# A fused graph-attention and attention layer on one core: score masks moved from TensorE to VectorE, output rows written a turn later

### Which function is being tuned?

```
# layer 0: graph attention with 4 heads of 256, then one of 256
e    = f1[:, None] + f2[None, :]              # per head and graph, 128 x 128
e    = where(adj > 0, leaky_relu(e, 0.01), -1e9)
h    = elu(softmax(e) @ Wh)                   # heads side by side: 1024 features
out  = elu(softmax(masked leaky(f1' + f2')) @ (h @ W_out))
y    = layernorm(relu(out @ w1 + b1) @ w2 + b2 + out) * gamma + beta
x1   = layernorm(x + y)
# layer 1: masked attention with 8 heads of 32
a    = softmax(where(adj == 0, -inf, q @ k.T / sqrt(32))) @ v
out  = layernorm(x1 + a @ Wo.T + bo)
```

### Which lines change?

- The mask matmuls of add_scores_0, add_scores_1 and add2_scores go. VectorE adds the mask after the leaky maximum, one 128-column block at a time, with the operation that stage C uses: it adds the mask, negates, and leaves the minimum, which is minus the maximum. It takes the place of a tensor_reduce. The exponentials then read with scale -1.
- gat2_high and gat2_low, until now at the end of a turn, come at the start of the next, between the two leaky steps of stage A.
- The low part of graph 1's heads (gat_low_1) is made by GpSimd, behind xb.
- On VectorE, y2 stands behind hid_low; the product h_t moves from bank b7 to b6.
- ScalarE writes the output rows one turn later (a new lag O of 6), behind the two slope steps of stage A; one more turn is added at the end.

```diff
...
 EPS = 1e-5
-LAGS = {"X": 0, "A": 1, "B": 2, "D": 3, "C": 4, "E": 5}
+LAGS = {"X": 0, "A": 1, "B": 2, "D": 3, "C": 4, "E": 5, "O": 6}
 LOW = 32
...
     ("proj", "b7", "E", "y2_ready"), ("qk_scores_0", "d0", "C", "qk_exp_0"), ("qk_scores_1", "d1", "C", "qk_exp_1"),
-    ("ffn1", "b4", "D", "hid_high"), ("wh2_0", "b5", "B", "wh2_ready_0"), ("h_t", "b7", "D", "h_t_ready"),
+    ("ffn1", "b4", "D", "hid_high"), ("wh2_0", "b5", "B", "wh2_ready_0"), ("h_t", "b6", "D", "h_t_ready"),
     ("ffn2", "b4", "D", "y_ready"), ("wh2_1", "b7", "B", "wh2_ready_1"), ("wh_0", "d0", "A", "wh_ready_0"),
...
         qk_pt = sb("qk_pt", [P, RT, OB, G, P])
-        gap = sb("gap", [P, 2])
+        gap = sb("gap", [P, 5])
         qk_sum = sb("qk_sum", [P, RT, OB * G])
...
                         "gat2_ready gat2_low qk_rec_ready_0 qk_rec_ready_1 qk_norm_0 qk_norm_1 "
-                        "gat_ready_0 gat_ready_1 gat_high_1 gat_low_1 mha_t_low y2_ready y2_stats y2_mv")
+                        "gat_ready_0 gat_ready_1 gat_high_1 mha_t_low y2_ready y2_stats y2_mv")
 
         pool_done = sems("xb_ready vare_ready rstd_ready vare1_ready rstd1_ready vare2_ready rstd2_ready "
-                         "shift2_ready minus_mean2 x1b_ready h_ready gat_low_0")
+                         "shift2_ready minus_mean2 x1b_ready h_ready gat_low_0 gat_low_1")
         gat_high = [act_done["gat_high_0"], dve_done["gat_high_1"]]
-        gat_low = [pool_done["gat_low_0"], dve_done["gat_low_1"]]
+        gat_low = [pool_done["gat_low_0"], pool_done["gat_low_1"]]
         x_landed = [ctx.enter_context(nc.semaphore(f"x_landed_{i}")) for i in range(2)]
...
                     one(Count(FULL + u, 2, turn))
-            for i in range(NG, NG + LAGS["E"]):
+            for i in range(NG, NG + LAGS["O"]):
                 one(Count(i))
...
                     sp.dma_start(x_res[:, par], x_groups[:, g["B"].value()]).then_inc(xres_landed[par], 16)
-                if "E" in live:
-                    par = g["E"].base % 2
-                    sp.wait_ge(act_done["out_ready"], g["E"].plus(1).value())
-                    sp.dma_start(out_groups[:, g["E"].value()], out_s[:, par]).then_inc(stored[par], 16)
+                if "O" in live:
+                    par = g["O"].base % 2
+                    sp.wait_ge(act_done["out_ready"], g["O"].plus(1).value())
+                    sp.dma_start(out_groups[:, g["O"].value()], out_s[:, par]).then_inc(stored[par], 16)
 
...
                         by_graph = ps[:].rearrange("p (h b m) -> p b h m", h=2, b=G)
-                        pe.matmul(ps[:], ident_b[:], mask4[:].rearrange("p a n -> p (a n)"), start=True, stop=True)
                         for b in range(G):
                             pe.matmul(by_graph[:, b], f_t[:, b, :], pick_r[:, 2 * hp:2 * hp + 2, :],
-                                      start=False, stop=False, skip_group_check=True)
+                                      start=(b == 0), stop=False, skip_group_check=True)
                         for h in range(2):
...
                     pe.wait_ge(dve_done["f2_t_ready"], n_b)
-                    pe.matmul(ps[:, 0:G * P], ident_b[:], mask4[:, 0:G, :].rearrange("p a n -> p (a n)"),
-                              start=True, stop=True)
                     pe.matmul(ps[:, 0:G * P], pick2_r[:, 1, :], f2_t[:].rearrange("p b n -> p (b n)"),
-                              start=False, stop=True, skip_group_check=True).then_inc(pe_done["add2_scores_done"], 1)
+                              start=True, stop=True).then_inc(pe_done["add2_scores_done"], 1)
                 if C:
...
             def body(g, live, it):
-                X, A, B, D, C, E = [stage in live for stage in "XABDCE"]
-                n_x, n_a, n_b, n_d, n_c, n_e = [g[stage].plus(1).value() for stage in "XABDCE"]
+                X, A, B, D, C, O = [stage in live for stage in "XABDCO"]
+                n_x, n_a, n_b, n_d, n_c, n_o = [g[stage].plus(1).value() for stage in "XABDCO"]
                 if it.first(3):
                     act.wait_ge(prepared["b1_ready"], 1)
-                if A:
-                    for hp in range(HA // 2):
-                        act.wait_ge(pe_done[f"add_scores_done_{hp}"], n_a)
-                        act.activation(flat(add_p[:, 2 * hp:2 * hp + 2], "h b m"), at(f"add_scores_{hp}")[:], ACT.Copy,
-                                       scale=SLOPE).then_inc(act_done[f"slope_{hp}"], 1)
+                def slope(hp):
+                    act.wait_ge(pe_done[f"add_scores_done_{hp}"], n_a)
+                    act.activation(flat(add_p[:, 2 * hp:2 * hp + 2], "h b m"), at(f"add_scores_{hp}")[:], ACT.Copy,
+                                   scale=SLOPE).then_inc(act_done[f"slope_{hp}"], 1)
+
+                if A:
+                    slope(0)
+                if D:
+                    act.wait_ge(dve_done["gat2_ready"], n_d)
+                    act.activation(gat2_gp[0][:], gat2_g, ACT.Copy).then_inc(act_done["gat2_high"], 1)
+                if A:
+                    slope(1)
+                if O:
+                    par = g["O"].base % 2
+                    act.wait_ge(pool_done["shift2_ready"], n_o)
+                    if g["O"].base >= 2:
+                        act.wait_ge(stored[par], g["O"].half().times(16).value())
+                    for b in range(G):
+                        a = act.activation(out_s[:, par, b], y2[:, par, b], ACT.Identity, bias=shift2[:, b:b + 1],
+                                           scale=rstd2[:, b:b + 1])
+                    a.then_inc(act_done["out_ready"], 1)
 
...
                         t = add_p[:, j // G, j % G, :]
-                        a = act.activation(t, t, ACT.Exp, bias=add_max[:, j:j + 1], accum_out=add_sum[:, j:j + 1])
+                        a = act.activation(t, t, ACT.Exp, bias=add_max[:, j:j + 1], scale=-1.0,
+                                           accum_out=add_sum[:, j:j + 1])
                     a.then_inc(act_done[f"add_exp_{hp}"], 1)
...
                         .then_inc(act_done["v_ready"], 1)
-                if E:
-                    par = g["E"].base % 2
-                    act.wait_ge(pool_done["shift2_ready"], n_e)
-                    if g["E"].base >= 2:
-                        act.wait_ge(stored[par], g["E"].half().times(16).value())
-                    for b in range(G):
-                        a = act.activation(out_s[:, par, b], y2[:, par, b], ACT.Identity, bias=shift2[:, b:b + 1],
-                                           scale=rstd2[:, b:b + 1])
-                    a.then_inc(act_done["out_ready"], 1)
                 if D:
...
                     for b in range(G):
-                        a = act.activation(add2_p[:, b], add2_p[:, b], ACT.Exp, bias=add2_max[:, b:b + 1],
+                        a = act.activation(add2_p[:, b], add2_p[:, b], ACT.Exp, bias=add2_max[:, b:b + 1], scale=-1.0,
                                            accum_out=add2_sum[:, b:b + 1])
...
                                    bias=-1.0).then_inc(act_done["gat2_exp"], 1)
-                if B:
-                    act.wait_ge(dve_done["gat2_ready"], n_b)
-                    act.activation(gat2_gp[0][:], gat2_g, ACT.Copy).then_inc(act_done["gat2_high"], 1)
 
...
             def body(g, live, it):
-                A, D, C, E = ("A" in live), ("D" in live), ("C" in live), ("E" in live)
-                n_a, n_d, n_c, n_e = [g[stage].plus(1).value() for stage in "ADCE"]
+                A, B, D, E = [stage in live for stage in "ABDE"]
+                n_a, n_b, n_d, n_e = [g[stage].plus(1).value() for stage in "ABDE"]
                 if it.first(2):
...
                     p.then_inc(pool_done["xb_ready"], 1)
+                if B:
+                    pool.wait_ge(dve_done["gat_high_1"], n_b)
+                    pool.tensor_tensor(flat(gat_gp[1][:, 1], "k n"), gat_g[:, 1, :], flat(gat_gp[0][:, 1], "k n").bitcast(F32),
+                                       ALU.subtract).then_inc(pool_done["gat_low_1"], 1)
+                if D:
                     pool.wait_ge(act_done["h_t_ready"], n_d)
...
                     dve.wait_ge(prepared["b1_ready"], 1)
-                if A:
-                    for hp in range(HA // 2):
-                        dve.wait_ge(act_done[f"slope_{hp}"], n_a)
-                        p2 = flat(add_p[:, 2 * hp:2 * hp + 2], "h b m")
-                        dve.tensor_tensor(p2, at(f"add_scores_{hp}")[:], p2, ALU.max)\
-                            .then_inc(dve_done[f"leaky_{hp}"], 1)
-                        dve.wait_ge(dve_done[f"leaky_{hp}"], n_a)
-                        dve.tensor_reduce(add_max[:, hp * HA // 2 * G:(hp + 1) * HA // 2 * G],
-                                          add_p[:, 2 * hp:2 * hp + 2].rearrange("p h b m -> p (h b) m"), AX, ALU.max,
-                                          negate=True).then_inc(dve_done[f"add_max_{hp}"], 1)
+
+                def leaky_max(hp):
+                    dve.wait_ge(act_done[f"slope_{hp}"], n_a)
```

(42 more changed lines are left out.)

### What did one profiled run look like?

How to read it: one execution, slowest core, us unless ns; L and a number is a source line. 1 busy time by engine, 2 the same in 40 slices (tenths; PEclk the granted TensorE clock), 3 DMA queues, 4 the chain that set the end, 5 groups by cost and what they waited for, 6 DMA issues and landing times.

```text
span 1155.4 us, 27130 instructions
## 1 busy us (share of the span) xinstructions
PE 1096.5 (95%) x9688; PEld 1017.0 (88%) x9688; DVE 908.4 (79%) x2735; ACT 889.1 (77%) x2733; POOL 387.1 (34%) x496
## 2 busy tenths in 40 slices
PE   6889999999999999999999999999999999999874
PEld 5778999999999999999999999999999999999763
DVE  2557788888888888888888888888888888888753
ACT  4457778878887887888788788877877887788654
POOL 1333234232333433233343333334323233342321
PEclk9999999999999999999999999999999999999987
DMA  8000010000000000000000000000000000000000
GB/s 266 20 19 20 1 29 29 29 1 29 28 27 27 27 27 4 23 27 27 27 27 27 12 15 27 27 27 27 27 23 4 27 27 27 27 18 20 10 11 18
DMA packets 27874, 32.34 MB, mean 28 GB/s; under 512 B 2694, under 2 KB 23434, under 8 KB 27578
## 3 DMA queue, kind: packets, MB, share of 16 engines
q1 hardware_dynamic: 27184, 31.47, 8.8%
q10 hardware_dynamic: 650, 0.34, 0.1%
HBM read 23.41 MB, written 8.39 MB: 28 GB/s over the span
## 4 chain that ended last, share of the span: by engine, by line
PE 42%; DVE 38%; issue 7%; ACT 7%; POOL 5%; DMA 0%; DVEq 0%; POOLq 0%; ACTq 0%
PE b L383 17%; PE d L560 7%; DVE d L978 5%; PE d L383 5%; DVE stats L935 3%; PE b L646 3%; PE b L625 3%; DVE add_p L965 3%; DVE qk_max L978 3%; DVE qk_p L1013 3%; POOL rstd L858 2%; DVE add_p L1032 2%; DVE gat_gp_low L996 2%; DVE add_max L968 2%; ACT out_s L770 2%
## 5 line engine op out<-in xcount | busy, mean ns | idle before, releaser
L708 ACT ACTIVATE qk_p<-d,qk_max 128x128 f32<-128x128 f32 x512 | 179.3, 411 | 3.4 <-DVE qk_max L978 3.4
L879 POOL TENSOR_TENSOR h_res<-h_res,b_r 128x256 f32<-128x256 f32 x64 | 46.8, 752 | 305.2 <-ACT h_res L699 305.2
L383 PE MATMUL b<-wo_w_high,gat_gp_high 128*128 128x258 f32 x512 | 145.0, 283 | 2.5 <-DVE add_p L965 2.5
L856 POOL TENSOR_TENSOR vare<-mv,eps 128x2 f32<-128x2 f32 x96 | 62.2, 648 | 252.3 <-DVE mv L942 252.3
L383 PE MATMUL b<-wo_w_high,gat_gp_low 128*128 128x258 f32 x512 | 144.2, 282 | 0.0
L383 PE MATMUL b<-wo_w_low,gat_gp_high 128*128 128x258 f32 x512 | 144.1, 282 | 0.0
L718 ACT ACTIVATE wh<-d 128x1024 f32<-128x1024 f32 x64 | 65.7, 1027 | 93.1 <-PE d L383 93.1
L904 POOL TENSOR_TENSOR gat_gp_low<-gat_g,gat_gp_high 128x1024 fp32r<-128x1024 f32 x32 | 77.1, 2409 | 170.9 <-ACT gat_gp_high L803 170.9
L978 DVE CUSTOM_DVE_ANT_0 d<-d,mask 128x128 f32<-128x128 f32 x512 | 130.5, 331 | 2.0 <-issue 2.0
L560 PE MATMUL d<-add_pt,wh 128*128 128x128 f32 x1024 | 128.0, 278 | 3.2 <-ACT wh L718 3.2
L708 ACT ACTIVATION_READ_ACCUMULATOR qk_p<-d,qk_max 128x1 f32 x512 | 128.8, 252 | 0.0
(11 more groups left out here) (182 smaller groups left out, 3574.5 us busy)
## 6 DMA issues: line engine op xcount, KB each, us to landing
x_in<-in_xT SPq DMA_DIRECT2D x32, 256.0 KB, 3.1
x_res<-in_x SPq DMA_DIRECT2D x32, 256.0 KB, 3.2
out_x<-out_s SPq DMA_DIRECT2D x32, 256.0 KB, 2.2
gat_g<-in_W_headsT SPq DMA_DIRECT2D x1, 1024.0 KB, 5.2
wh<-in_W_heads SPq DMA_DIRECT2D x2, 512.0 KB, 7.9
qk_p<-in_W_outT SPq DMA_DIRECT2D x1, 1024.0 KB, 10.8
shared<-in_W_out SPq DMA_DIRECT2D x1, 1024.0 KB, 13.2
qk_pt<-in_w SPq DMA_DIRECT2D x2, 256.0 KB, 8.9
```

Of the source, the lines that this page charges most:

```text
L383: mm = pe.matmul(dst, lhs[a][k], rhs[b][k], start=(k == 0 and i == 0), stop=(k == n - 1 and i == 2))
L708: a = act.activation(qk_p[:, r, ob, b, :], at(f"qk_scores_{half}")[:, j * P:(j + 1) * P], ACT.Exp, bias=mx[:, j:j + 1], scale=-1.0, accum_ ...
L856: pool.tensor_tensor(vare[:], var, eps[:], ALU.add).then_inc(vare_ready, 1)
L879: p = pool.tensor_tensor(h_res[:, b], h_res[:, b], b2_r[:], ALU.add)
```

### How long did it take before?

| | before |
|---|---|
| time, median of 3 | 1159.28 us (1158.08 to 1159.53) |
| profiled execution, its own time | 1157.43 us |
| its span in the trace | 1155.4 us |
| PE busy | 1096.5 us (95%) |
| DVE busy | 908.4 us (79%) |
| ACT busy | 889.1 us (77%) |
| POOL busy | 387.1 us (34%) |
| chain that ended last: PE, DVE, ACT, POOL | 42%, 38%, 7%, 5% |
| granted TensorE clock | 0.988 |

### Did it help?

New time over old: 1.0228, so slower.

The changed kernel takes 1184.09 us (median of 4 runs, 1182.55 to 1187.64) against 1159.25 us before: 1.0228 times as long, 95% interval 1.0209 to 1.0246. It is slower by 24.8 us, where 12 us of gain had been forecast. The profiled execution spans 1182.2 us, 26.8 us more than before.

What follows compares the result with a forecast made beforehand. TensorE was taken to bound the steady state. A gross gain of 0.78 us a turn, less a wait of about 0.4, left 0.38 net; times 32 groups that is 12 us, so 1147 us, range 1137 to 1158.

Steps and rivals of the forecast that it cites:

- TensorE bounds the steady state: In a steady turn of 33.53 us TensorE sets the time, its only notable idle time being 0.14 us a turn.
- The masks cost 0.52 and 0.12 us a turn: On TensorE, removing both 512-column mask matmuls saves about 0.52 us a turn, and the 256-column one some 0.12.
- The 0.14 us ahead of the q product: TensorE's idle time waiting for x1's low part; moving ScalarE's output rows should close most of the 0.14 us.
- The first FFN product then waits 0.4 us for gat2_low: TensorE arrives at 606.95, VectorE's gat2_low at 607.35 behind the mask passes, so about 0.4 us is lost a turn.
- GpSimd makes graph 1's low part long before the second W_out product: Moving this low part to GpSimd just meets its deadline at TensorE's second W_out product; no cost counted.
- y2 behind hid_low pays for the longer mask passes: On VectorE, hid_low coming in front of y2 makes up for the longer mask passes; no loss counted.
- the extra turn is short: The turn added at the end of the kernel holds only one short output step.
- The rival named: VectorE's eight mask passes step at 0.33 us, 0.64 more before hid_low, stalling the second FFN product: 1164 us; slower: chance 0.08.

### Why was the prediction wrong?

The main cause of the 24.8 us is one part of the change, the low part of graph 1's heads (128x1024, 2.4 us) on GpSimd. With that part alone put back on VectorE the kernel took 1145.49 us instead of 1184.09, faster than before by 1.0%; with that part alone added to the kernel before it took 1189.62 us instead of 1158.47. The step of the prediction that failed is the one that let this move cost nothing, because GpSimd would have the low part ready long before TensorE's second W_out product. It costs in two ways:

- In the start-up (17.8 us lost in three turns, and 2.0 of them with the low part on VectorE too, so that the move costs some 16). GpSimd came to it only behind the low parts of the small weights; TensorE waited 9.1 us for it and went on with matmuls that stepped at 0.21 us instead of 0.12, as part of the time from 50 to 70 us was granted 1.2 GHz instead of 2.4. With it ahead of the small weights the kernel took 1174.78 us, 9.3 less. In the fourth turn a mask pass of VectorE still took 2.25 us there, and TensorE waited 4.7 for what follows it, against 2.29 with the low part on VectorE.
- In every turn (0.76 us; over the 28 turns behind the start-up 21 us, of which 8 are the loss and 13 the gain that the rest of the change brings). GpSimd's operation starts 0.8 us after graph 1's high part has started, and is under way when VectorE comes to its first mask pass, and that pass took 1.08 us instead of 0.29. gat2_low moved back as much, and TensorE waited 0.83 us a turn ahead of the first FFN product. The steady turn was 33.80 us with it and 33.04 without.

What holds the pass is that both engines read SBUF at once and VectorE reads it twice: with its scores read from PSUM instead, and GpSimd's operation beside it as before, the pass took 0.29 us and the turn 33.13. In the fourth turn of that kernel the next operation with two SBUF inputs was held instead, for 1.80 us instead of 0.69. The changed kernel shows the same in the same turn: the leaky maximum, one input in PSUM, took its usual 0.68 us at 628.31, beside the GpSimd operation that held the pass behind it. The Trainium skill says so ("SBUF — State Buffer", Who interferes with whom): a VectorE instruction with two SBUF inputs contends with a GpSimd instruction that reads SBUF; the shared port pair is an exclusive lock, and the order of issue decides who blocks. The traces agree: GpSimd's operation had begun first each time, held operations took 1.08, 1.42, 1.80 and 2.25 us, and those of 128 columns ended 0.15 us behind the end of GpSimd's, those of 512 columns 0.55 us behind it. Both are 0.14 us less than their usual 0.29 and 0.69, so each ended as if it had begun 0.14 us before GpSimd's was done.

Point by point, each step of the prediction and what was found:

- TensorE bounds the steady state: right where nothing new holds it. It stood idle for 0.14 us a turn before and for 0.1 with the low part on VectorE, but for 0.88 in the changed kernel.
- The masks cost 0.52 and 0.12 us a turn: a little high. The two wide ones cost 0.45: from the start of the product ahead of them to the attention scores 2.44 us passed before and 1.99 after. From the first matmul of the scores it was 1.48 and then 1.11, because the eight score matmuls alone take 1.11 us and not 0.96. The third cost 0.1 (0.66 us became 0.56 between its neighbours).
- The 0.14 us ahead of the q product mostly close: right, 1.4 us in ten turns became 0.4.
- The first FFN product then waits 0.4 us for gat2_low, net gain 0.38 us: the wait was 0.83 us in the changed kernel. For the kernel without the move to GpSimd the sum was a little low: the first FFN product started 0.22 us later than at the usual step, as the mask passes stepped at 0.21 us and not 0.25, and the turn took 33.04 us instead of 33.53, a gain of 0.49. That this kernel took 1145.49 us, close to the 1147 of the forecast, is in part luck: the steady turn gained 0.11 us more than forecast, and the start-up lost 2 us that the forecast had put at nothing.
- GpSimd makes graph 1's low part long before the second W_out product: the step that failed. It holds in the steady state and is beside the point, for what it delays there is VectorE; and it doesn't hold in the third turn, where the low part came 9.1 us late. The forecast looked only at this deadline and put no price on what runs beside the moved operation, nor on what GpSimd has ahead of it in its queue.
- y2 behind hid_low pays for the longer mask passes, and the extra turn is short: no stall showed. TensorE had no idle time ahead of the second FFN product, and from VectorE's last gat_gp_high of graph 1 to the end it was 82.4 us, against 83.0 before.
- The rival named (the passes on SBUF step at 0.33 us and stall the second FFN product) had the right engine, but neither the cause nor the place: the passes stepped at 0.21, one of them stood, and the stall came ahead of the first FFN product.

The kernel before had shown it. In its start-up, with GpSimd at the weights' low parts (1.29 us each), VectorE's operation on 4 columns took 1.21 us and not 0.20; and in a steady turn GpSimd's operation on 2 columns took 1.12 us when it met VectorE's normalisation, and not 0.20:

```profile
55.41 1.26 DVE L1064 CAST f<-wh 128x4 fp32r<-128x4 f32 x1
56.71 1.21 DVE L1066 TENSOR_TENSOR f<-wh,f 128x4 f32<-128x4 f32 x1
...
617.53 1.23 DVE L1032 TENSOR_TENSOR add_p<-add_p,add_rec 128x1024 f32<-128x1024 f32 x1
...
623.48 0.14 DVE L1064 CAST f<-wh 128x4 fp32r<-128x4 f32 x1
```

```profile
56.61 1.29 POOL L866 TENSOR_TENSOR wk_w_low<-qk_pt,wk_w_high 128x512 fp32r<-128x512 f32 x1
...
617.68 1.12 POOL L856 TENSOR_TENSOR vare<-mv,eps 128x2 f32<-128x2 f32 x1 [3.15 <-DVE mv L942]
...
623.65 0.20 POOL L856 TENSOR_TENSOR vare<-mv,eps 128x2 f32<-128x2 f32 x1 [4.06 <-DVE mv L942]
```

The cast (L1064) has a single input, in SBUF, and took 1.26 us there and 0.14 in a steady turn. So two SBUF inputs are not the only case in which VectorE is held; what sets this one apart no run tried.

A duration five or six times that of the same operation elsewhere is a wait that the columns of idle time don't have.

About 2 us of the start-up stay unexplained in detail: with the low part on VectorE the first four turns still took 2 us more than before (93.55 against 91.50 us from VectorE's first gat_gp_high of graph 1 to its fourth), with a granted clock of 0.89 from 30 to 90 us against 0.97. In the fourth turn TensorE's matmuls stepped at 0.21 us there from 71.5 us on, before its 2.29 us of waiting began. Whether the missing mask matmuls cause it wasn't tried alone, so the cause stays open. Nor were the later output rows or the order of y2 run by themselves.

### What carries over to other kernels?

Before work moves from VectorE to GpSimd, look which operations of VectorE with two SBUF inputs will run beside it, and whether one of them lies on the path to TensorE: GpSimd's 2.4 us held such an operation for 0.8 us in each turn, and reading one input from PSUM freed it. Ask the same of operations with one SBUF input, as a cast was held too (1.26 us instead of 0.14). Then walk through the prologue too: in an in-order queue the moved operation stands behind all that the engine does once, and here putting it ahead of six small weights gave back 9.3 us.

### What did the runs show of the hardware that was not expected?

- The hold goes by what is left of GpSimd's operation, not by the size of the held one: 4 columns took 1.21 us instead of 0.20, 128 columns 1.08 or 2.25 instead of 0.29, 512 columns 1.42 or 1.80 instead of 0.69.
- The pace of a mask pass goes by where it writes: 0.21 us a step with output in SBUF, whether the scores come from SBUF or PSUM, and 0.25 with scores and output in PSUM (stage C).
- A wait of 9.1 us at the start cost TensorE more than 9.1 us: the 24 matmuls behind it took 4.52 us (62.35 to 66.87, the start of the next product), where 24 of the same shape take 2.88 (613.75 to 616.63) in the kernel before at full clock.
